# The last six steps of a pipelined image stage in an order of their own

### Which function is being tuned?

```python
h = tok(x)                                   # 5 shifted sums, layernorm of 768-wide patches, @ W + b -> 64 x 196 x 192
h = h + attn(layernorm(h))                   # 12 heads of 16; q and k each layernormed per head; softmax; projection
y = layernorm(h)
scores = softmax(mean(y, tokens) @ Wg.T)     # 3 experts, the best one taken
h = h + scores[best] * (gelu(y @ W1[best] + b1[best]) @ W2[best] + b2[best])
```

### What does the change do?

Steps 58 to 65 are no longer run by `step`. After `over_images`, each engine has a written list for images 57 to 63, in an order that differs from the steps'. `last` is image 63, and the second argument is the distance from it: `exps(last, -5, 3)` is head 3 of image 58. The hooks are gone: `load_expert`, `expert_high`, `expert_stack` and `expert_low` are entries of the lists, and `expert_low` comes in two parts. Part 0 is the low half of W1, part 1 that of W2 with the rows of b1. The set of operations is the same.

```diff
+        DRAIN = 6
...
-            for n in range(B - 8, B + LAG):
+            for n in range(B - 8, B - DRAIN):
                 step(Image(engine, n, n % 4))
... (sync: save_h1)
-                for e in (1, 2):
-                    if im.stands_at(B - 7 + 2 * e - d):
-                        load_expert(e)
... (sync, the list)
+            save_h1(last, -5)
+            load_expert(1)
+            save_h1(last, -4)
+            save_y2(last, -5)
+            save_y2(last, -4)
+            save_y2(last, -3)
+            load_expert(2)
+            save_h1(last, -3)
... (scalar: norm_h1)
-                for e in range(E):
-                    if im.stands_at(B - 6 + 2 * e - d):
-                        expert_high(e)
... (scalar, the end of the list)
+            exps(last, 0, 10)
+            exps(last, 0, 11)
+            expert_high(2)
+            high_a(last, 0)
+            norm_h1(last, -1)
+            high_y2(last, -1)
+            norm_h1(last, 0)
+            high_y2(last, 0)
... (vector)
-            def expert_low(e):
+            def expert_low(e, part):
...
+                if part == 0:
+                    (the two low halves of W1)
+                else:
+                    (the low half of W2, then the rows of b1)
... (vector: residual)
-                for e in range(E):
-                    if im.stands_at(B - 5 + 2 * e - d):
-                        expert_low(e)
... (vector, from the middle of the list)
+            low_y(last, -1)
+            expert_low(0, 0)
+            stats_tokens(last, -1)
+            sum_qk(last, -1, 0)
+            expert_low(0, 1)
+            sum_qk(last, -1, 1)
...
+            norm_qk(last, 0, 1)
+            expert_low(1, 0)
+            low_qk(last, 0, 0)
...
+            low_y2(last, -3)
+            expert_low(1, 1)
+            residual(last, -2)
... (vector, the end of the list)
+            turn_o(last, 0, 2)
+            norm_attn(last, 0)
+            low_a(last, 0)
+            turn_a(last, 0)
+            low_y2(last, -1)
+            expert_low(2, 0)
+            residual(last, 0)
+            stats_h1(last, 0)
+            low_y2(last, 0)
+            expert_low(2, 1)
... (tensor, the end of the list)
+            scores(last, 0, 5)
+            project_mm(last, -1)
+            weigh(last, 0, 2)
+            turn_y2(last, -1)
+            project_mm(last, 0)
+            turn_y2(last, 0)
```

More of the change, by code:

```diff
@@ L445, in _ @@
             over_images(sp, step)
+            last = Image(sp, B - 1, (B - 1) % 4)
+            save_h1(last, -6)
+            save_y2(last, -7)
+            save_y2(last, -6)
+            save_h1(last, -5)
[6 more added lines that the diff above has]
+            save_h1(last, -3)
+            save_y2(last, -2)
+            save_h1(last, -2)
+            save_y2(last, -1)
+            save_h1(last, -1)
+            save_h1(last, 0)
+            save_y2(last, 0)
             for s in range(2):
@@ L587, in root_h1 @@
                 pool.tensor_tensor(shift2, minus_mean2, rstd2, ALU.mult).then_inc(ln2_stat[2], 1)
-                for e in range(E):
-                    if im.stands_at(B - 5 + 2 * e - d):
-                        expert_stack(e)
             @of_image
@@ L613, in _ @@
             over_images(pool, step)
+            last = Image(pool, B - 1, (B - 1) % 4)
+            root_tokens(last, -4)
+            add_rows(last, -2)
+            add_cols(last, -2)
+            shift_normed_tokens(last, -4)
+            root_normed_tokens(last, -4)
+            sum_squares(last, -3)
+            root_h1(last, -7)
+            add_own(last, -2)
+            add_rows(last, -1)
+            root_tokens(last, -3)
+            add_cols(last, -1)
+            shift_normed_tokens(last, -3)
+            root_normed_tokens(last, -3)
+            sum_squares(last, -2)
+            add_own(last, -1)
+            root_h1(last, -6)
+            sum_squares(last, -1)
+            root_tokens(last, -2)
+            add_rows(last, 0)
+            shift_normed_tokens(last, -2)
+            root_normed_tokens(last, -2)
+            add_cols(last, 0)
+            add_own(last, 0)
+            root_h1(last, -5)
+            root_tokens(last, -1)
+            sum_squares(last, 0)
+            shift_normed_tokens(last, -1)
+            root_normed_tokens(last, -1)
+            expert_stack(0)
+            root_h1(last, -4)
+            root_tokens(last, 0)
+            shift_normed_tokens(last, 0)
+            root_normed_tokens(last, 0)
+            root_h1(last, -3)
+            root_h1(last, -2)
+            expert_stack(1)
+            root_h1(last, -1)
+            expert_stack(2)
+            root_h1(last, 0)
         @block.scalar
@@ L766, in _ @@
             over_images(act, step)
+            last = Image(act, B - 1, (B - 1) % 4)
+            exps(last, -6, 10)
+            exps(last, -6, 11)
+            high_y(last, -4)
+            keys(last, -5, 1)
+            exps(last, -5, 0)
+            exps(last, -5, 1)
+            square_qk(last, -4, 0)
+            square_qk(last, -4, 1)
+            exps(last, -5, 2)
+            exps(last, -5, 3)
+            exps(last, -5, 4)
+            exps(last, -5, 5)
+            values(last, -4)
@@ new lines, in _ @@
+            exps(last, -5, 6)
+            exps(last, -5, 7)
+            norm_h1(last, -7)
+            high_a(last, -6)
+            high_qk(last, -4, 0)
+            high_qk(last, -4, 1)
+            high_y2(last, -7)
+            exps(last, -5, 8)
+            exps(last, -5, 9)
+            keys(last, -4, 0)
+            square_x(last, -2)
+            exps(last, -5, 10)
+            exps(last, -5, 11)
+            high_y(last, -3)
+            exps(last, -4, 0)
+            exps(last, -4, 1)
@@ new lines, in _ @@
+            keys(last, -4, 1)
+            exps(last, -4, 2)
+            square_qk(last, -3, 0)
+            exps(last, -4, 3)
+            square_qk(last, -3, 1)
+            values(last, -3)
+            exps(last, -4, 4)
+            exps(last, -4, 5)
+            exps(last, -4, 6)
+            exps(last, -4, 7)
+            square_x(last, -1)
+            high_qk(last, -3, 0)
+            high_qk(last, -3, 1)
+            norm_h1(last, -6)
+            exps(last, -4, 8)
+            high_a(last, -5)
@@ new lines, in _ @@
+            exps(last, -4, 9)
+            keys(last, -3, 0)
+            exps(last, -4, 10)
+            exps(last, -4, 11)
+            high_y2(last, -6)
+            high_y(last, -2)
+            keys(last, -3, 1)
+            exps(last, -3, 0)
+            exps(last, -3, 1)
+            square_qk(last, -2, 0)
+            square_qk(last, -2, 1)
+            exps(last, -3, 2)
+            exps(last, -3, 3)
+            values(last, -2)
+            exps(last, -3, 4)
+            exps(last, -3, 5)
@@ new lines, in _ @@
+            expert_high(0)
+            exps(last, -3, 6)
+            exps(last, -3, 7)
+            high_qk(last, -2, 0)
+            high_qk(last, -2, 1)
+            high_a(last, -4)
+            square_x(last, 0)
+            norm_h1(last, -5)
+            keys(last, -2, 0)
+            exps(last, -3, 8)
+            high_y2(last, -5)
+            high_y(last, -1)
+            keys(last, -2, 1)
+            exps(last, -3, 9)
+            square_qk(last, -1, 0)
+            exps(last, -3, 10)
@@ new lines, in _ @@
+            exps(last, -3, 11)
+            exps(last, -2, 0)
+            square_qk(last, -1, 1)
+            exps(last, -2, 1)
+            exps(last, -2, 2)
+            exps(last, -2, 3)
+            exps(last, -2, 4)
+            values(last, -1)
+            exps(last, -2, 5)
+            exps(last, -2, 6)
+            high_a(last, -3)
+            norm_h1(last, -4)
+            exps(last, -2, 7)
+            high_qk(last, -1, 0)
+            high_qk(last, -1, 1)
+            high_y2(last, -4)
@@ new lines, in _ @@
+            keys(last, -1, 0)
+            exps(last, -2, 8)
+            exps(last, -2, 9)
+            keys(last, -1, 1)
+            exps(last, -2, 10)
+            high_y(last, 0)
+            exps(last, -2, 11)
+            exps(last, -1, 0)
+            exps(last, -1, 1)
+            square_qk(last, 0, 0)
+            square_qk(last, 0, 1)
+            exps(last, -1, 2)
+            exps(last, -1, 3)
+            expert_high(1)
+            exps(last, -1, 4)
+            exps(last, -1, 5)
@@ new lines, in _ @@
+            high_a(last, -2)
+            exps(last, -1, 6)
+            exps(last, -1, 7)
+            high_qk(last, 0, 0)
+            exps(last, -1, 8)
+            high_qk(last, 0, 1)
+            exps(last, -1, 9)
+            norm_h1(last, -3)
+            keys(last, 0, 0)
+            high_y2(last, -3)
+            exps(last, -1, 10)
+            exps(last, -1, 11)
+            values(last, 0)
+            exps(last, 0, 0)
+            exps(last, 0, 1)
+            exps(last, 0, 2)
+            exps(last, 0, 3)
@@ new lines, in _ @@
+            keys(last, 0, 1)
+            exps(last, 0, 4)
```

(281 more changed lines are left out.)

### Where does the old version spend its time?

The page is one execution under the profiler, slowest core; times in us unless marked ns, Lnnn a source line. Parts: engine busy times, 40 slices in busy tenths (PEclk is TensorE's granted clock), DMA queues, the critical chain, the costliest instruction groups (busy, mean ns, idle before and its releaser), DMA issues.

```text
span 1424.6 us, 44447 instructions
## 1 busy us (share of the span) xinstructions
PE 1331.8 (93%) x14888; PEld 1118.2 (78%) x14888; DVE 1165.7 (82%) x3393; ACT 1034.0 (73%) x2377; POOL 845.5 (59%) x914
## 2 busy tenths in 40 slices
PE   5899999999999999999999999998639999999998
PEld 3677777777777777777777777776439999999998
DVE  5688888888888888888888888887757777777776
ACT  1578888888888888888888888886625555555554
POOL 6788888888888888888888888884100000000000
PEclk8899999999999999999999999998759999999999
DMA  6243323324224233233233233231112232333332
GB/s 189 74 132 121 115 92 126 105 92 133 97 94 137 92 100 131 92 109 122 92 115 116 92 123 108 93 106 58 60 52 71 82 91 81 90 84 87 87 85 76
DMA packets 76575, 142.66 MB, mean 100 GB/s; under 512 B 10887, under 2 KB 59241, under 8 KB 76491
## 3 DMA queue, kind: packets, MB, share of 16 engines
q1 hardware_dynamic: 76524, 142.02, 31.7%
HBM read 109.86 MB, written 32.11 MB: 100 GB/s over the span
## 4 chain that ended last, share of the span: by engine, by line
PE 59%; DVE 19%; issue 8%; ACT 6%; POOL 1%; DVEq 0%; DMA 0%; ACTq 0%; SPq 0%; POOLq 0%
PE bank L1212 18%; PE bank L1439 13%; PE bank L1302 6%; PE bank L1355 5%; PE bank L1341 5%; PE bank L1240 4%; ACT arena L661 4%; PE bank L1319 3%; PE bank L1263 3%; DVE arena L887 2%; DVE bank L939 2%; DVE bank L971 2%; DVE bank L1009 2%; DVE arena L962 2%; ACT arena L648 2%
## 5 line engine op out<-in xcount | busy, mean ns | idle before, releaser
L1212 PE MATMUL bank<-arena 128*128 128x196 f16 (+3 forms) x3200 | 381.3, 266 | 6.7 <-DMA arena<-y_scratch 3.5
L694 ACT ACTIVATE arena<-bank 98x392 f32<-98x392 f32 x768 | 341.5, 503 | 47.0 <-PE bank L1319 46.5
L1212 PEld LDWEIGHTS bank<-arena 128*128 128x128 f16 (+2 forms) x3200 | 298.6, 109 | 38.3 <-issue 5.6
L1240 PE MATMUL bank<-arena 128*98 128x193 f32 x1536 | 282.3, 333 | 5.3 <-ACT arena L675 3.9
L1240 PEld LDWEIGHTS bank<-arena 128*98 128x98 f32 x1536 | 242.9, 165 | 24.7 <-issue 14.2
L1439 PE MATMUL bank<-arena 128*98 128x192 f16 x2304 | 221.0, 246 | 0.0
L1439 PEld LDWEIGHTS bank<-arena 128*98 128x98 f16 x2304 | 198.8, 124 | 0.0
L531 POOL TENSOR_TENSOR arena<-arena 128x1260 f32<-128x1260 f32 x64 | 182.8, 2856 | 7.3 <-DMA arena<-in_own 7.3
L782 ACT ACTIVATE arena<-arena 128x392 f16<-128x392 f32 x192 | 101.8, 530 | 104.0 <-PE bank L1439 103.9
L550 POOL TENSOR_TENSOR arena<-arena 128x1176 f32<-128x1176 f32 x64 | 172.2, 2690 | 0.4
L1341 PE MATMUL bank<-arena 98*32 98x196 f32 x3072 | 156.5, 336 | 2.5 <-issue 2.5
(11 more groups left out here) (119 smaller groups left out, 2235.4 us busy)
## 6 DMA issues: line engine op xcount, KB each, us to landing
arena<-in_opposite SPq DMA_DIRECT2D x64, 675.0 KB, 4.1
arena<-in_own SPq DMA_DIRECT2D x64, 588.0 KB, 5.4
h_scratch<-arena SPq DMA_DIRECT2D x64, 147.0 KB
arena<-h_scratch SPq DMA_DIRECT2D x64, 147.0 KB
out<-arena SPq DMA_DIRECT2D x64, 147.0 KB
y_scratch<-arena SPq DMA_DIRECT2D x128, 49.0 KB, 4.5
y_scratch<-arena SPq DMA_DIRECT2D x64, 98.0 KB, 4.2
arena<-y_scratch SPq DMA_DIRECT2D x64, 98.0 KB, 2.5
```

The source lines that it names most:

```text
L694: last = act.activation(prob[h], S[h % 2][0:T, 0:2 * G], ACT.Exp, scale=HD ** 0.5 / (S_QK * S_QK))
L1212: last = pe.matmul(dst, left(x_half, w_half, chunk, slice(0, rows)), right(x_half, w_half, chunk, slice(0, rows)), start=(n == 0), stop=(n ...
L1240: last = pe.matmul(X[0:T, j * (D + 1):(j + 1) * (D + 1)], xcat[s][:, c, j * T:(j + 1) * T], tok_full[:, c], start=(c == 0), stop=(c == CB ...
```

### How fast was the old version?

| | before |
|---|---|
| median of 3 runs | 1428.28 us (1422.89 to 1429.99) |
| profiled execution, its own time | 1426.43 us |
| its span in the trace | 1424.6 us |
| PE busy | 1331.8 us (93%) |
| DVE busy | 1165.7 us (82%) |
| ACT busy | 1034.0 us (73%) |
| POOL busy | 845.5 us (59%) |

### What happened to the run time?

The kernel now needs 0.96% less time.

| | before | changed |
|---|---|---|
| median | 1426.20 us (1422.89 to 1429.99, 4 runs) | 1412.69 us (1410.53 to 1413.09, 4 runs) |
| profiled execution: span, granted clock | 1424.6 us, 0.972 | 1411.3 us, 0.975 |

The ratio is 0.9904, 95% interval 0.9879 to 0.9930: 13.5 us less. The written lists replace eight steps, 58 to 65, and also hold what was left of image 56.

The account below looks back on a forecast made before the run. TensorE was taken to bound the steady part, but not the stretch from roughly 941 us to near 1057 us, where the change acts. Gains of net 5, 7 and 4 us sum to 16 us: 1412 us, range 1402 to 1424.

Parts of the forecast that it names:

- Expert 2's splits leave the tail: At the end of the image stage: moving ScalarE's 2.4 us and half of VectorE's 4.8 us gives about 7 us, net 5.
- Experts 0 and 1: Earlier in the last images: their splits, 7.2 us each, move into gaps, giving back 7 us of 14.4.
- Closer overlap of the images and a steadier clock: In the drain: fewer idle stretches keep the granted clock up and images overlap more closely, 4 us for both.
- The way to the other side: Fixed order wrong in one place on some engine: six waits of 3 us leave 1430 us; slower by over 0.5%: 0.06.

### Why was the prediction right in its total, and off in its parts?

The forecast was 1412 us with a range of 1402 to 1424; 1412.69 us were measured. It had three terms, 16 us in sum against a median of 1428.28 us; measured are 13.5 us between medians, and 13.8 in the trace, from TensorE's turning of y2 of image 55 to its first product of the expert stage.

The main cause of the 13.8 us is what the three experts' weight splits cost. With every instruction of the splits cut to 8 columns (thinned, for short) that stretch takes 115.9 us in the old order, so they cost 20.9 of its 136.8 us; the changed kernel thinned in the same way takes 119.3 us, so they cost 3.7 of its 123.0. The new order without them is no gain at all, but a loss of 3.4 us: 20.9 - 3.7 - 3.4 = 13.8. These are single traces, and two kernels with the same lists up to the turned y2 of image 62 differed by 1.9 us up to there; the medians point the same way (1414.46 us for the thinned old order, 1418.35 for the thinned new one, the zeroing of the weight arrays included in both), but their intervals overlap. So the size of the 3.4 us is the weakest of the three numbers.

- *Expert 2's splits leave the tail, 7 us, less 2 us ahead of the gate: net 5.* Right in mechanism and nearly in size. With only the places of the splits changed and the old order kept, the interval between the turned y2 of the last two images fell from 14.95 to 8.94 us, 6.0, and the start of the expert stage came 2.0 later: net 4.0 (3.7 by the thinned kernels, as the thinned old order needed 9.4 for that interval). Of ScalarE's 2.4 us only 1.3 were on the path: TensorE was still turning y2 of image 62 beside it until 1040.81, and ScalarE's pass over the turned y2 began at 1042.17 instead of the usual 0.95 us behind the turn's start at 1039.89. The whole 4.8 us of VectorE were on it.
- *Experts 0 and 1: half of 14.4 us comes back, 7 us.* They cost 15.4 us in the old order up to image 62 (the sum of the intervals up to there, before less thinned) and 1.8 in the new one: 13.6 came back, nearly twice the term. Of these, 8.4 are idle time of TensorE, not far from the 7; that is luck, as the forecast took half of the blocks without a row that showed which part. The other 5.2 are TensorE's own work running slower behind the waits: between the turned y2 of images 58 and 59 the same matmuls kept it busy 19.99 us at a mean granted clock of 0.74, and 14.70 us at 1.00 with the splits thinned. The forecast had the clock, in its third term.
- *Closer overlap of the images and a steadier clock: 4 us for both.* The failed step. The steadier clock is real: without the splits in the way TensorE is busy 5.2 us less. But the closer overlap gives back 0.9 us of idle time at most, and the new order by itself costs 4.3 us: thinned, TensorE is busy 93.89 us for the same 986 instructions that take 89.57 in the old order, at a mean granted clock of 0.82 against 0.86. The order alone thus loses 3.4 us where the forecast had a gain, and the two parts together come to 1.8 us, less than half of 4. Why the clock is lower in the new order was not tried.
- *The way to the other side: one place wrong in the order, and the engines wait in turn.* It did not happen in the changed kernel, but its mechanism is real: with the experts' work back in its old places the new order took 1433.98 us, ratio 1.0079 (1.0047 to 1.0111). One block, the low half of expert 0 put back behind the residual sum of image 59, cost 4.5 us in the trace and took the kernel to 1418.31 us.

By the forecast's own terms, 5, 7 and 4 us came out as 3.7, 8.4 and 1.8. That the time itself lies 0.7 us from 1412 is partly luck: the 16 us were taken from the median of three runs, 1428.28 us, and with a fourth run it is 1426.20. What the forecast missed is that the parts do not add: in the trace the new places in the old order gain 5.5 us, the new order with the old places loses 7.8, and both together gain 13.8. In the new order the low half of expert 0 at its old place falls amid the root steps of image 62's queries and keys and ahead of the statistics of h1 of image 59, and both wait for it. In the old order the new neighbours leave a cost of 15.4 us; which of them is to blame was not tried.

The second part of expert 2's low half was moved ahead of the last low half of y2, into 4.3 us in which VectorE was idle. This started the expert stage 2.0 us sooner after image 63, and gave 1.4 us back between images 62 and 63, because GpSimd's instructions on the path were held up beside it, the first of them by 1.0 us. The kernel took 1411.67 us, not to be told from the changed one.

### What carries over to other kernels?

Price side work in a pipelined stage by thinning it in place. Here it cost 20.9 us for 21.6 us of blocks (three times 2.4 on ScalarE and 4.8 on VectorE), but that the two are so near is no rule: 15.2 us were idle time of the bound engine, and 5.7 us the same matmuls at a lower granted clock behind it. Compare the clock and the busy time of the same work, over the same stage, and not over the same microseconds. An order and the places of extra blocks in it are one choice: in the trace the places alone kept 5.5 of the 13.8 us (1422.68 us, not to be told from the kernel before by its time), and the order alone lost 7.8. And a gap of an engine is free only if nothing that runs beside it on another engine slows down: look at the neighbours' durations, not only at the idle time.

### What did the runs show of the hardware?

A small GpSimd operation on 98x2 values takes 0.20 us, and took 1.21 us beside VectorE's split of 128x1152 values with both inputs in SBUF; it ended at 1033.30, VectorE's at 1033.25. In the changed kernel it is seen at expert 0, where VectorE runs that split from 980.84 to 982.19 us and the rest of the block behind it. The first of the two operations below otherwise takes 0.20 us and the second 0.70:

```profile
980.56 1.68 POOL L583 TENSOR_TENSOR arena<-arena 98x2 f32<-98x2 f32 x1 [3.29 <-DVE arena L1092]
982.32 1.02 POOL L591 TENSOR_TENSOR arena<-arena 98x2 f32<-98x2 f32 x1
```

The Trainium skill says in "SBUF — State Buffer", section "Who interferes with whom", that a VectorE instruction with two inputs in SBUF contends with a GpSimd instruction that reads SBUF. By that rule the GpSimd operation waits out the other one, and the trace agrees with 1.21 us for 0.20, where VectorE had begun 0.16 us earlier. At expert 0 the GpSimd operation had begun 0.28 us ahead of the split by the trace, and took 1.68 us all the same.

The last images' intervals hang on TensorE's clock. The changed kernel's projection takes 1.15 to 1.19 us for 12 matmuls up to image 60 and 2.13 to 2.16 us from image 61 on, as the granted clock falls from 1.00 (2.4 GHz) to 0.50 (1.2 GHz) between 1000 and 1010 us, after a wait of 2.28 us for ScalarE's exponentials. It stayed at 0.50 from 1010 to 1020 with TensorE busy 8.62 of 10 us. In the kernel before it had fallen by the end of a wait of 2.44 us at 974 us, and was at 1.00 again from 985 to 990. With the second part of expert 2's low half moved ahead of the last low half of y2, the projection of image 62 ran at the full clock (1.16 us), and the time from the turned y2 of image 61 to that of image 62 was 7.8 us instead of 9.1.
